# Drives of a selective scan: half of them by 128-row products on TensorE, half by VectorE into PSUM

## The edit

TensorE makes the drives of the first pair of sequences (bp = 0), VectorE those of the second (bp = 1), in every stage. TensorE's drive is two products of all 128 rows by 512 columns in place of four products of 64 rows by 256 columns in two phases; its diagonals are full 128x128 ones, for two sequences, and there are four sets instead of three. The two drive buffers in PSUM stay, one for each engine. v is transposed for the first pair of sequences only, two tiles at a time. B is now broadcast from DRAM for all 16 states, one load of 4 states by 2 sequences per stage, in two buffers.

```diff
-    TH = T // 2
+    HALF = 2 * T
...
-    def by_pe(i):
-
-        return i // 4 % NQ < NQ - 1
-
-    def pe_units(i):
-        return sum(by_pe(j) for j in range(i))
-
-    PE_UNITS = pe_units(UNITS)
...
-    FILLS = lay([("dt", 2), ("gtp", 6), ("z0", 3), ("gtp", 7), ("dt", 3), ("z1", 0), ("z1", 1), ("vt", 2), ("z1", 2),
-                 ("vt", 3), ("z1", 3), ("turn", 0), ("turn", 1)], 0, 13.3)
+    FILLS = lay([("dt", 2), ("gtp", 6), ("z0", 3), ("gtp", 7), ("dt", 3), ("z1", 0), ("z1", 1), ("z1", 2),
+                 ("vt", 1), ("z1", 3), ("turn", 0), ("turn", 1)], 0, 13.3)
...
-    REST += lay([("vtn", 0), ("vtn", 1), ("zn", 2)], 59, 62.4)
+    REST += lay([("vtn", 0), ("zn", 2)], 59, 62.4)
...
-    BD_AT = (END["bturn", 0] + 2, 60, 62)
+    BD_AT = (END["bturn", 0] + 2, 60, 62, 63)
...
-        bt = sb("bt", [P, SEQS, N])
-        ident2 = sb("ident2", [P, TH])
-        bd = sb("bd", [P, NQ - 1, SEQS, 4, TH])
-        b_bc = sb("b_bc", [P, 4, SEQS, T])
+        bt = sb("bt", [P, 2, N])
+        bd = sb("bd", [P, NQ, 2, 4, T])
         dt = sb("dt", [P, 4, TOK])
         v = sb("v", [P, 4, TOK])
-        vt = sb("vt", [P, 4, SEQS, P])
+        vt = sb("vt", [P, 2, 2, 2, P])
...
+        b_bc = sb("b_bc", [P, 2, 4, 2, T])
...
+            wait(sp, s_scan, upto(UNITS, g, 4 * (s - 1)))
+            sp.dma_start(b_bc[:, s % 2].rearrange("p n b t -> p n (b t)"),
+                         bc_dram[par, n:n + 4, HALF:TOK].partition_broadcast(P)).then_inc(s_b[s % 2], 16)
             wait(sp, s_hc, upto(UNITS, g, 4 * (s - 1)))
             sp.dma_start(c_bc[:, s % 2].rearrange("p n b t -> p n (b t)"),
-                         c_dram[par, 4 + n:8 + n, :].partition_broadcast(P)).then_inc(s_c[s % 2], 16)
-
-        def load_b(sp, g):
-            wait(sp, s_scan, upto(UNITS, g))
-            sp.dma_start(b_bc[:].rearrange("p n b t -> p n (b t)"), c_dram[g[1], 0:4, :].partition_broadcast(P)) \
-                .then_inc(s_b, 16)
...
             def turn_v(g, what):
-                kind, k = what
+
+                kind, kq = what
                 ga = after(g) if kind == "vtn" else g
                 o = take_bank(g, what)
-                wait(pe, s_v, upto(K, ga, k + 1))
-                for b in range(SEQS):
-                    mm = pe.transpose(o[:, b * T:(b + 1) * T], v[:, k % 4, b * T:(b + 1) * T], ident[:])
+                wait(pe, s_v, upto(K, ga, 2 * kq + 2))
+                for kb in range(2):
+                    for b in range(2):
+                        at = (2 * kb + b) * P
+                        mm = pe.transpose(o[:, at:at + P], v[:, (2 * kq + kb) % 4, b * T:(b + 1) * T], ident[:])
                 mm.then_inc(s_filled, 1)
...
-            def multiply_drive(g, i, phase):
-
-
-                if not by_pe(i):
-                    return
-                if i >= UNITS:
-                    g, i = after(g), i - UNITS
-                kq, nq, kb, bp, k = parts(i)
-                if phase == 0:
-                    if nq == 0 and bp == 0:
-                        wait_read(pe, *((g, ("vt", k)) if k > 1 else (before(g), ("vtn", k))))
-                    if kq == 0 and kb == 0 and bp == 0:
-                        wait(pe, s_bd, upto(NQ - 1, g, nq + 1))
-                    wait(pe, s_scan, upto(UNITS, g, i - 1))
-                else:
-                    wait(pe, s_half, upto(2 * PE_UNITS, g, 2 * pe_units(i) + 2))
-                for half in range(2):
-                    b = half ^ phase
-                    at = slice(half * TH, (half + 1) * TH)
-                    pe.matmul(drive[:, i % 2, b, :, at], vt[at, k % 4, 2 * bp + b],
-                              bd[at, nq, 2 * bp + b].rearrange("p n t -> p (n t)"), start=True, stop=True) \
-                        .then_inc(s_drv if phase else s_half, 1)
+            def multiply_drive(g, i):
+
+                if i == UNITS:
+                    g, i = after(g), 0
+                kq, nq, kb, _, k = parts(i)
+                if nq == 0 and kb == 0:
+                    wait_read(pe, *((g, ("vt", kq)) if kq else (before(g), ("vtn", 0))))
+                if kq == 0 and kb == 0:
+                    wait(pe, s_bd, upto(NQ, g, nq + 1))
+                wait(pe, s_scan, upto(UNITS, g, i - 1))
+                for b in range(2):
+                    mm = pe.matmul(drive[:, 0, b].rearrange("p n t -> p (n t)"), vt[:, kq % 2, kb, b],
+                                   bd[:, nq, b].rearrange("p n t -> p (n t)"), start=True, stop=True)
+                mm.then_inc(s_drv, 1)
...
-                    ahead = not last or h < UNITS - 2
-                    if ahead:
-                        multiply_drive(g, h + 2, 0)
+                    if h % 2 == 0 and not (last and h == UNITS - 2):
+                        multiply_drive(g, h + 2)
                     if not first or h > 0:
                         add_states(g, h - 1)
-                    if ahead:
-                        multiply_drive(g, h + 2, 1)
...
             def make_drive(g, i):
-                kq, nq, kb, bp, k = parts(i)
-                if bp == 0:
+                kq, nq, kb, _, k = parts(i)
+                s = i // 4
+                if nq == 0:
                     wait(dve, s_v, upto(K, g, k + 1))
-                if kq == 0 and kb == 0 and bp == 0:
-                    wait(dve, s_b, upto(16, g, 16))
+                if kb == 0:
+                    wait(dve, s_b[s % 2], upto(8 * STAGES, g, 16 * (s // 2 + 1)))
                 wait(dve, s_scan, upto(UNITS, g, i - 1))
-                dve.tensor_tensor(drive[:, i % 2],
-                                  seq(v[:, k % 4])[:, 2 * bp:2 * bp + 2].unsqueeze(2).broadcast_to([P, 2, 4, T]),
-                                  b_bc[:, :, 2 * bp:2 * bp + 2].rearrange("p n b t -> p b n t"), ALU.mult) \
-                    .then_inc(s_tt, 1)
+                dve.tensor_tensor(drive[:, 1],
+                                  seq(v[:, k % 4])[:, 2:4].unsqueeze(2).broadcast_to([P, 2, 4, T]),
+                                  b_bc[:, s % 2].rearrange("p n b t -> p b n t"), ALU.mult).then_inc(s_tt, 1)
             def scan(g, i):
                 c, bp = i // 2, i % 2
                 o = flat(hbuf[:, i % HRING])
-                if by_pe(i):
-                    wait(dve, s_drv, upto(2 * PE_UNITS, g, 2 * pe_units(i) + 2))
+                if bp == 0:
+                    wait(dve, s_drv, upto(CHUNKS, g, c + 1))
+                    wait(dve, s_dec, upto(4 * CHUNKS, g, 4 * c + 4))
                 else:
-                    wait(dve, s_tt, upto(UNITS - PE_UNITS, g, i - pe_units(i) + 1))
-                if bp == 0:
-                    wait(dve, s_dec, upto(4 * CHUNKS, g, 4 * c + 4))
+                    wait(dve, s_tt, upto(CHUNKS, g, c + 1))
                 wait(dve, s_sum, upto(UNITS, g, i + 1 - HRING))
-                dve.tensor_tensor_scan(o, flat(dec[:, c % 2, 2 * bp:2 * bp + 2]), flat(drive[:, i % 2]), 0.0,
+                dve.tensor_tensor_scan(o, flat(dec[:, c % 2, 2 * bp:2 * bp + 2]), flat(drive[:, bp]), 0.0,
                                        ALU.mult, ALU.add).then_inc(s_scan, 1)
...
-                    if h + 1 < UNITS and not by_pe(h + 1):
+                    if h % 2 == 0:
...
-                wait(pool, s_drv, upto(2 * PE_UNITS, ga, 8 * (nq + 2 - NQ)))
+                wait(pool, s_drv, upto(CHUNKS, ga, 2 * (nq + 1 - NQ)))
                 nc.gpsimd.tensor_tensor(
                     bd[:, nq],
-                    ident2[:].unsqueeze(1).unsqueeze(1).broadcast_to([P, SEQS, 4, TH]),
-                    bt[:, :, 4 * nq:4 * nq + 4].unsqueeze(3).broadcast_to([P, SEQS, 4, TH]),
+                    ident[:].unsqueeze(1).unsqueeze(1).broadcast_to([P, 2, 4, T]),
+                    bt[:, :, 4 * nq:4 * nq + 4].unsqueeze(3).broadcast_to([P, 2, 4, T]),
```

More of the change, by code:

```diff
@@ L74, in lay @@
         return fills
-    FILLS = lay([("dt", 2), ("gtp", 6), ("z0", 3), ("gtp", 7), ("dt", 3), ("z1", 0), ("z1", 1), ("vt", 2), ("z1", 2),
-                 ("vt", 3), ("z1", 3), ("turn", 0), ("turn", 1)], 0, 13.3)
+    FILLS = lay([("dt", 2), ("gtp", 6), ("z0", 3), ("gtp", 7), ("dt", 3), ("z1", 0), ("z1", 1), ("z1", 2),
+                 ("vt", 1), ("z1", 3), ("turn", 0), ("turn", 1)], 0, 13.3)
     FIRST = [f for f in FILLS if f[0] != "gtp"]
-    MIDDLE = lay([("out", 0), ("dt", 4), ("out", 1), ("dt", 5), ("out", 2), ("vt", 4), ("turn", 2), ("turn", 3),
-                  ("vt", 5), ("out", 3)], 13.3, 30.5)
+    MIDDLE = lay([("out", 0), ("dt", 4), ("out", 1), ("dt", 5), ("out", 2), ("turn", 2), ("turn", 3), ("vt", 2),
+                  ("out", 3)], 13.3, 30.5)
     FILLS += MIDDLE
@@ L84, in mamba_program @@
     PLAN[END["gate", 0]].insert([f for f, _, _ in PLAN[END["gate", 0]]].index(("out", 2)), (("gate", 0), 0, KC))
-    FIRST.insert(FIRST.index(("vt", 4)), ("gate", 0))
+    FIRST.insert(FIRST.index(("turn", 2)), ("gate", 0))
     REST = lay([("conv", 0), ("dt", 6), ("gt", 0), ("conv", 1), ("gt", 1), ("conv", 2), ("dt", 7), ("conv", 3),
```

(58 more changed lines are left out.)

2 lines of the change are left out of this document (removed).

## What the kernel has to compute

```python
x_dbl = einsum('bsd,ed->bse', u, x_proj_w)
dt_r, B, C = split(x_dbl, [64, 64 + 16], axis=-1)
dt = softplus(einsum('bsr,dr->bsd', dt_r, dt_proj_w) + dt_proj_b)
A = -exp(A_log)
def step(h, inp):                         # h: batch x 1024 channels x 16 states
    dA = exp(dt_t[:, :, None] * A)
    h = h * dA + (dt_t * u_t)[:, :, None] * B_t[:, None, :]     # v = dt*u; v*B is the "drive"
    y = einsum('bdn,bn->bd', h, C_t)
y = (ys + u * D_param) * silu(z)
out = x + gate * (y @ out_proj_w.T)
```

## Baseline

| | before |
|---|---|
| time, median of 3 (lowest to highest) | 9263.79 us (9253.26 to 9281.14) |
| the profiled execution: its own time, its span | 9284.81 us, 9283.0 us |
| TensorE (PE) busy | 8248.3 us, 89% |
| weight loads (PEld), beside the products | 4523.3 us, 49% |
| VectorE (DVE) busy | 6374.6 us, 69% |
| ScalarE (ACT) busy | 4592.0 us, 49% |
| GpSimd (POOL) busy | 5963.6 us, 64% |
| idle of PE before drive products (L573), total, on VectorE's scan | 282.8 us, 276.6 us |
| idle of VectorE's scan (L928), of it on drive products | 965.8 us, 763.4 us |
| products of 512 columns by line (L484), busy | 2048 records in 1052.7 us |
| accumulating transposes (L592), busy | 16384 records in 2336.4 us |
| multiply by C on GpSimd (L1039), busy, mean | 5222.2 us, 2558 ns |

### Its profile

One profiled execution on the slowest core, in us unless ns is written; L12 is line 12 of the kernel. 1 busy time (PEld: TensorE's weight loads), 2 busy tenths in 40 slices (PEclk: granted clock), 3 DMA queues, 4 the chain that ended last, 5 costly groups with the idle time before them and its releaser, 6 DMA issues.

```text
span 9283.0 us, 115327 instructions
## 1 busy us (share of the span) xinstructions
PE 8248.3 (89%) x39696; PEld 4523.3 (49%) x39696; DVE 6374.6 (69%) x4247; ACT 4592.0 (49%) x7301; POOL 5963.6 (64%) x3051
## 2 busy tenths in 40 slices
PE   7889898898988989888998889888898988989888
PEld 4444444444444444444444444444444444444444
DVE  5666666667666676667667666676666766667666
ACT  4545545445454454554545445454455454545443
POOL 4666666666666666666666666666666666666666
PEclk9999999999999999999999999999999999999999
DMA  3222222222222222222222222222222222222222
GB/s 110 80 80 91 100 105 87 83 91 96 101 88 86 87 99 102 91 83 87 96 101 94 91 81 93 102 95 91 80 91 101 105 80 89 90 95 104 87 82 89
DMA packets 227025, 854.56 MB, mean 92 GB/s; under 512 B 22145, under 2 KB 23169, under 8 KB 156738
## 3 DMA queue, kind: packets, MB, share of 16 engines
q1 hardware_dynamic: 226370, 846.25, 25.8%
HBM read 811.05 MB, written 35.13 MB: 91 GB/s over the span
## 4 chain that ended last, share of the span: by engine, by line
POOL 45%; issue 43%; PE 8%; DVE 2%; ACT 1%; POOLq 1%; DMA 0%; SPq 0%; DVEq 0%; ACTq 0%
POOL hbuf L1039 39%; POOL v L1047 2%; PE drive L573 2%; PE y L592 2%; DVE hbuf L928 2%; POOL bd L1056 1%; PE bank L542 1%; POOL x_res L1087 1%; PE bank L468 1%; PE bank L484 1%; POOLq L155 1%; DVE u_mem L891 0%; POOL newton L1078 0%; ACT dec L680 0%; PE bank L495 0%
## 5 line engine op out<-in xcount | busy, mean ns | idle before, releaser
L1039 POOL TENSOR_TENSOR hbuf<-hbuf,c_bc 128x1024 f32<-128x1024 f32 x2048 | 5222.2, 2558 | 3162.4 <-DVE hbuf L928 3141.1
L928 DVE TENSOR_TENSOR_SCAN hbuf<-dec,drive 128x1024 f32<-128x1024 f32 x2048 | 4631.9, 2277 | 965.8 <-PE drive L573 763.4
L680 ACT ACTIVATE dec<-dt,a_neg 128x508 f32<-128x508 f32 x4096 | 2665.0, 711 | 1292.8 <-DVE hbuf L928 1291.7
L573 PE MATMUL drive<-bd,vt 64*128 64x256 f32 x12288 | 2222.1, 441 | 282.8 <-DVE hbuf L928 276.6
L592 PE MATMUL y<-ident,hbuf 128*128 128x128 f32 x16384 | 2336.4, 288 | 144.8 <-POOL hbuf L1039 143.6
L592 PEld LDWEIGHTS y<-ident,hbuf 128*128 128x128 f32 x16384 | 1906.9, 147 | 897.8 <-issue 584.1
L573 PEld LDWEIGHTS drive<-bd,vt 64*128 64x128 f32 x12288 | 963.7, 191 | 1616.3 <-issue 982.5
L468 PE MATMUL bank<-xnt,w_conv 128*128 128x512 f32 x2048 | 1127.6, 671 | 267.7 <-DVE u_mem L891 264.2
L484 PE MATMUL bank<-wzo,xnt 128*128 128x512 f32 x2048 | 1052.7, 622 | 105.2 <-DVE dt L904 96.2
L891 DVE SCALAR_TENSOR_TENSOR u_mem<-bank,conv_k,u_mem 128x508 f32<-128x508 f32 (+2 forms) x768 | 570.2, 742 | 836.5 <-ACT u_mem L734 818.5
L542 PE MATMUL bank<-wzo,u_mem 128*128 128x512 f32 x2048 | 1040.3, 627 | 71.9 <-ACT xnt L726 71.1
(11 more groups left out here) (74 smaller groups left out, 4030.8 us busy)
## 6 DMA issues: line engine op xcount, KB each, us to landing
c_bc<-c_dram SPq DMA_DIRECT2D x512, 1024.0 KB, 4.7
wzo<-in_in_proj_wt SPq DMA_DIRECT2D x62, 1024.0 KB, 6.7
wzo<-in_out_proj_wt SPq DMA_DIRECT2D x62, 1024.0 KB, 7.0
xs<-in_x SPq DMA_DIRECT2D x64, 512.0 KB, 3.8
b_bc<-c_dram SPq DMA_DIRECT2D x32, 1024.0 KB, 6.9
gate_bc<-gate_rows_dram SPq DMA_DIRECT2D x128, 256.0 KB, 5.5
x_res<-in_x SPq DMA_DIRECT2D x128, 256.0 KB, 3.9
out<-x_res SPq DMA_DIRECT2D x128, 256.0 KB, 5.2
```

Source lines behind the costliest of these rows:

```text
L573: pe.matmul(drive[:, i % 2, b, :, at], vt[at, k % 4, 2 * bp + b], bd[at, nq, 2 * bp + b].rearrange("p n t -> p (n t)"), start=True, stop=T ...
L680: nc.scalar.activation(dec[:, c % 2, :, n, 1:T], seq(dt[:, k % 4])[:, :, 1:T], ACT.Exp, scale=a_neg[:, k, 4 * nq + n:4 * nq + n + 1]).then ...
L928: dve.tensor_tensor_scan(o, flat(dec[:, c % 2, 2 * bp:2 * bp + 2]), flat(drive[:, i % 2]), 0.0, ALU.mult, ALU.add).then_inc(s_scan, 1)
L1039: nc.gpsimd.tensor_tensor(hbuf[:, i % HRING], hbuf[:, i % HRING], c_bc[:, s % 2, :, 2 * bp:2 * bp + 2].rearrange("p n b t -> p b n t"), AL ...
```

## Forecast, written ahead of the run

The prediction took TensorE, working in order and busy 8,248 of 9,283 us, as the bound. Its work falling to about 8,120 us, with idle time at 9.5% of the span, gave 8,970, stated as 8,990 us, in 8,720 to 9,350.

## On the chip

The edit cost 0.65% of the run time.

The changed kernel takes 9,321.31 us (median of 4 runs, 9,316.08 to 9,327.02) against 9,258.53 us (9,245.43 to 9,281.14) for the kernel before in the same comparison: ratio 1.0065, 95% interval 1.0043 to 1.0087. It is slower by 0.65%, where 3% faster was forecast.

The account below looks back on a forecast made before the run.

Parts of the forecast that it names:

- idle time: TensorE's 1,035 us of idle time, 283 us ahead of drives, was to fall from 11% to 9.5% of the span.
- The argument: TensorE can write its bank in a product of 2.05 us while VectorE does a scan and a drive, 3.75 us.
- TensorE's work: TensorE's busy time, 8,248 us before, was to end near 8,120 us through cheaper drives and fewer transposes of v.
- The drives themselves: TensorE's drives, 2,222 us before, were to take 2.05 to 2.2 us a unit, 2,090 to 2,250 us in all.
- the forecast 70 us: Sixteen transposes of v fewer per group, at 0.14 us each, were to take some 70 us from TensorE.
- VectorE and GpSimd: VectorE was to gain 752 us, to 7,127; GpSimd perhaps 0.45 ms, to 6.4 ms; neither was to pass TensorE.
- The strongest way to slower: In the convolutions' stretch banks come free later, TensorE waits, its clock drops: 9,440 us at 14% idle; chance of slower 0.25.

## Review

### Why the prediction was wrong

**Main cause.** The change puts a drive of VectorE, 1.22 us at best and 1.59 in the mean, ahead of each even unit's scan, 32 times a group, and the end of just that scan is what TensorE's next drive waits for, since it writes the PSUM banks that the scan reads. A drive of TensorE waited for the scan two units back in the kernel before too; but by the order of issue in the two kernels a drive of VectorE stood ahead of that scan for 4 of TensorE's 48 drives in a group, and now does for all 32. Behind TensorE's drive in its queue stand the convolution products; ScalarE's first tap waits for them, VectorE's three taps for that, and the next scan stands behind the taps. So the drive of VectorE lies in a closed loop of three engines' queues. With VectorE's drive moved behind the scan and nothing else changed, the kernel took 8,749.3 us instead of 9,321.3, 5.4% below the kernel before. The same move in the kernel before changed nothing (ratio 1.0008, 0.9998 to 1.0019), and the move made only in the 16 units of the convolutions already took the changed kernel to 8,900.3 us. The moved order also lets GpSimd's multiply begin earlier, but that is not where the time went: TensorE's wait for multiplies ahead of the state sums was 76 us in the changed kernel and 136 with the move, while its wait ahead of drives fell from 651 to 263. The cause lies in the order on VectorE under the new assignment.

**The step that failed: idle time.** The prediction let TensorE's idle time fall from 11% of the span to 9.5%, because VectorE's drives were spread evenly. It rose to 1,497 of 9,324.5 us, 16%. With the 7,828 us of work that TensorE turned out to have, an idle share of 9.5% would have given 8,650 us, so this term alone turned the forecast gain into a loss. The wait of TensorE's drives for scans alone rose from 277 to 651 us. The argument was that TensorE has a scan and a drive of VectorE, 3.75 us, in which to make a product of 2.05. That is right for the scan that needs this product. It overlooks the other half of the cycle: the same drive of VectorE delays the scan that TensorE must wait for before it begins. VectorE's work between two of its own points was counted as slack for TensorE, and is slack only if it stands behind the release and not ahead of it. Spread evenly, 32 drives did that instead of 16 in stages where TensorE had hardly a drive to make.

**TensorE's work: the direction was right, the size too small.** Forecast was about 8,120 us, measured 7,828 (8,248 before). The drives themselves came out above the 2,090 to 2,250 us that were forecast, at 2,316. A unit's drive took 1.96 us in the median, less than the 2.05 forecast, but 175 of the 1,024 took over 3.5 us, as at the half clock. The rest of TensorE's work fell by far more than the forecast 70 us (7,828 - 2,316 = 5,512 against 8,248 - 2,222 = 6,026). Taken line by line it fell by 336 us: convolution products 92, transposes that add the states 84, those of v 76, the output products 42, the products for z 28. The other 179 us are overlap, as records of different lines overlap for 853 us in place of 675 and the total counts them once. Why products that did not change took less time is not settled.

**VectorE and GpSimd: right.** 7,127 us was said for VectorE and 7,175 measured; 6.4 ms for GpSimd and 6.22 measured. Neither total passed TensorE's, as said, and neither told the time. When VectorE's drives were cut to a quarter of their elements, which took 834 us of its work away, the kernel fell by 432 us; when the same work was only put in another place it fell by 572.

**The strongest way to slower: right as to place and mechanism.** The prediction's own path to a slower kernel was that in the stretch of the convolutions the banks would come free later, TensorE would wait and its clock would drop, and that with an idle share of 14% this gives 9,440 us. The idle share came out above that, at 16%; the time stayed below 9,440 only because TensorE's work was some 290 us less than the forecast's. Units 32 to 47 of a group went from 82.9 to 90.3 us while the rest went from 204.5 to 198.0, and the mean granted clock went from 0.955 to 0.913. A slower kernel had a chance of 1 in 4, and should have had more: the stage in which VectorE had made all the drives, units 44 to 47, fell on the last convolutions. With all drives of these four units given back to VectorE, they fell from 26.5 to 19.3 us and the kernel to 9,130.7 us, though VectorE had more to do. That run took busy time from TensorE (37.0 to 30.0 us in units 40 to 47) and no idle time (10.0 to 10.4), so it fits a stretch in which TensorE, at its low clock, had too much to do, and does not show that its wait for a bank was the limit there.

**A second cause, not foreseen.** Fewer transposes of v shift the table of filling products by a unit here and there, and turn the banks of the later convolutions: convolutions 3 and 4 come to stand in the same bank. With the old table restored and v transposed a tile at a time, the changed kernel took 9,189.6 us, 132 less. All of it is TensorE's busy time, 195 us less at a higher mean clock (0.944 instead of 0.913), while its idle time rose by 57 us. Whether the shared bank or the shifted units did this was not separated.

**What stays open.** How the parts go together (132 us for the table, 191 for units 44 to 47, 572 for the order) is not known: no run combined them, and their sum is far more than the 63 us that the change cost. How much of the 572 us is the order itself and how much the clock is not separated either: of the 575 us between the two profiled executions 373 are TensorE's idle time and 202 its busy time, and with the move in the 16 units of the convolutions alone it was 187 and 240. No run held the clock fixed.

### What to carry to other kernels

When two engines produce operands for a third step in turn, list for each production what it waits for, and look at what stands in the queue ahead of that release; work of the same length can cost nearly all of itself there (1.14 of 1.22 us in the turn shown) and far less one place later. Where the order of issue is fixed by hand, a new split of the work needs a new order: try the move of one instruction before judging the split. Sums of busy time had the three engines that were forecast right to within 4% here and the sign of the result wrong; the waits between two engines, and their change by stretch of the loop, carry the answer.

### What the runs showed of the hardware

VectorE's drive and GpSimd's multiply stretch each other. In these timelines the drive takes 1.21 to 1.22 us and GpSimd's multiply 2.36 us alone; with the drive started just ahead of it the multiply takes 3.27 us, and a drive that started while a multiply was under way ended only after it, as here in the changed kernel:

```profile
4366.59 2.36 POOL L1010 TENSOR_TENSOR hbuf<-hbuf,c_bc 128x1024 f32<-128x1024 f32 x1 [5.31 <-DVE hbuf L899]
4367.01 3.03 DVE L886 TENSOR_TENSOR drive<-v,b_bc 128x1024 f32<-128x1024 f32 x1
```

The drive ended 1.09 us after the multiply (4370.04 and 4368.95). All 558 drives of the changed kernel that began under a multiply ended 1.09 to 1.12 us after it, however long the multiply still had to run. The Trainium skill, "SBUF — State Buffer", section "SBUF: two separate sides", calls the port pair of the two engines an exclusive lock that whoever comes first holds for the whole instruction, when VectorE reads two inputs from SBUF; these rows agree. The same shows in the drives of a quarter of the elements, 0.77 us in the mean: the 319 beside no multiply took 0.46 us, the 537 that began under one 0.99, and these ended 0.29 us after it. With all drives behind the scan, where the multiply begins at the same moment, GpSimd's multiply rose from 2,586 to 2,742 ns and the kernel was 572 us faster all the same: this contention was not what the time hung on.

TensorE's drive of 1.98 us took 3.78 us in the turn shown of the changed kernel. The granted clock had fallen before the drive's own wait began, as the rows of that stretch show:

```profile
4309.00:4323.00 14.00, 9.29 (x35) 4.61 (x34) 11.15 (x12) 8.44 (x15) 4.71 (x2) 1.00 0.31 109
4323.00:4329.80 6.80, 4.60 (x10) 2.40 (x10) 4.36 (x2) 5.72 (x4) 4.54 (x3) 0.50 0.02 8
```

So it was not the idle time of 2.20 us just ahead of the drive that lowered its clock. In the 14 us before the fall TensorE had stood idle for 1.47, 1.34 and 1.90 us; with VectorE's drive behind the scan the same three waits were 1.47, 0.21 and 1.89 us, the clock stayed at 1.00 and the drive took 1.98 us. In the stretch of units 40 to 43 the mean granted clock was 0.67 in the changed kernel, which is its lower level of 1.2 GHz for about two thirds of the time, and 0.90 before. Over a whole execution TensorE's clock stood at the lower level for 1,621 us in the changed kernel and for 940 us with the move.
